# A decoder layer with a selective scan: the order of ScalarE's exponentials and scaled copies within a round

**Profile.** How to read it: one execution, slowest core, us unless ns; L and a number is a source line. 1 busy time by engine, 2 the same in 40 slices (tenths; PEclk the granted TensorE clock), 3 DMA queues, 4 the chain that set the end, 5 groups by cost and what they waited for, 6 DMA issues and landing times.

```text
span 4145.7 us, 88951 instructions
## 1 busy us (share of the span) xinstructions
PE 3833.1 (92%) x24432; PEld 2868.2 (69%) x24432; DVE 3229.9 (78%) x4138; ACT 3094.4 (75%) x5465; POOL 2860.1 (69%) x2237
## 2 busy tenths in 40 slices
PE   6888999989999899998999999999999989999885
PEld 4665678866788668875688666886678866888542
DVE  6996589974999659995799848997599974999522
ACT  6996599945999459983799647995599945999311
POOL 5996189952999339982599817996289952999300
PEclk9999999999999999999999989999999999999997
DMA  4112044431445214442244413444144431444255
GB/s 143 53 53 69 13 137 152 152 114 36 145 152 156 80 57 153 152 139 67 93 153 151 136 46 112 153 152 129 37 130 152 152 108 51 144 153 140 69 177 178
DMA packets 199259, 480.60 MB, mean 116 GB/s; under 512 B 40336, under 2 KB 43152, under 8 KB 182544
## 3 DMA queue, kind: packets, MB, share of 16 engines
q1 hardware_dynamic: 186640, 435.93, 33.3%
q0 software_dynamic: 12416, 42.21, 3.0%
HBM read 407.73 MB, written 61.93 MB: 113 GB/s over the span
## 4 chain that ended last, share of the span: by engine, by line
PE 62%; issue 13%; DVE 8%; POOL 7%; ACT 6%; DMA 1%; DVEq 1%; POOLq 0%; ACTq 0%; SPq 0%
PE ps L589 13%; PE ps L578 12%; PE ps L498 11%; PE ps L481 10%; POOL hC L1424 6%; PE ps L515 6%; DVE hs L1230 4%; PE ps L740 3%; ACT v_tok L914 2%; PE ps L728 1%; PE ps L490 1%; DMA xg<-xs_dram 1%; PE ps L537 1%; ACT dA L874 1%; DVE pG L1116 1%
## 5 line engine op out<-in xcount | busy, mean ns | idle before, releaser
L1424 POOL TENSOR_TENSOR hC<-hs,c_bc 128x512 f32<-128x512 f32 x2048 | 2547.4, 1307 | 173.2 <-DVE hs L1230 153.6
L1230 DVE TENSOR_TENSOR_SCAN hs<-dA,ps 128x512 f32<-128x512 f32 x2048 | 2359.2, 1202 | 104.5 <-PE ps L589 60.3
L914 ACT ACTIVATE v_tok<-x1T,b_tok 128x512 f32<-128x512 f32 x2048 | 1408.3, 713 | 52.0 <-PE ps L589 48.2
L874 ACT ACTIVATE dA<-dtT,a_neg 128x508 f32<-128x508 f32 x2048 | 1402.0, 709 | 21.2 <-issue 13.4
L578 PE MATMUL ps<-ident,hC 128*128 128x128 f32 x8192 | 1245.4, 275 | 47.8 <-POOL hC L1424 13.4
L589 PEld LDWEIGHTS ps<-ident,v_tok 128*128 128x128 f32 x8192 | 968.7, 141 | 461.5 <-issue 291.1
L589 PE MATMUL ps<-ident,v_tok 128*128 128x128 f32 x8192 | 1244.8, 275 | 46.2 <-DVE hs L1230 30.7
L578 PEld LDWEIGHTS ps<-ident,hC 128*128 128x128 f32 x8192 | 943.2, 140 | 121.1 <-POOL hC L1424 115.7
L498 PE MATMUL ps<-w_gu,x2T 128*128 128x512 f32 x1216 | 622.8, 612 | 0.8 <-DVE acc L1126 0.8
L1438 POOL TENSOR_TENSOR v_tok<-alibi,negm 128x2048 f32<-128x2048 f32 x32 | 144.7, 4522 | 376.3 <-DVE hs L1283 310.4
L515 PE MATMUL ps<-w_down,hT 128*128 128x512 f32 x548 | 287.2, 613 | 10.8 <-ACT hT L848 8.0
(11 more groups left out here) (162 smaller groups left out, 3034.4 us busy)
## 6 DMA issues: line engine op xcount, KB each, us to landing
c_bc<-c_dram SPq DMA_DIRECT2D x512, 256.0 KB, 3.4
w_gu<-in_gu SPq DMA_DIRECT2D x128, 1024.0 KB, 7.0
w_down<-in_down SPq DMA_DIRECT2D x118, 512.0 KB, 3.9
xg<-xs_dram SPq DMA_DIRECT2D x120, 260.0 KB, 3.9
ys_dram<-pbc SPq DMA_DIRECT2D x110, 256.0 KB, 3.4
x_raw<-in_x SPq DMA_DIRECT2D x8, 1024.0 KB, 7.8
dA<-in_ctx SPq DMA_DIRECT2D x8, 1024.0 KB, 5.4
uT<-k_one SPq DMA_DIRECT2D x128, 64.0 KB, 2.0
```

Of the source, the lines that this page charges most:

```text
L874: act_fn(dA[:, c, :, 1:P], dtT[:, c, :].rearrange("p (b t) -> p b t", b=GB)[:, :, 1:P], ACT.Exp, scale=a_neg[:, c, bass.ds(n, 1)]).then_in ...
L914: act_fn(v_tok[:, slot, b, :], u_tok[:, b, :], ACT.Copy, scale=b_tok[:, b, bass.ds(n, 1)]).then_inc(v_act, 1)
L1230: v.tensor_tensor_scan(hs[:, c, :], dA[:, c, :, :].rearrange("p b t -> p (b t)"), bank(4 + (DC * j + c) % 3), 0.0, ALU.mult, ALU.add).then ...
L1424: g_.tensor_tensor(hC[:, c, :], hs[:, c, :], c_bc[:, j % AHEAD, :], ALU.mult).then_inc(hc_done, 1)
```

**Old kernel.**

- median of three runs: 4150.27 us (4144.43 to 4152.18)
- the profiled execution: 4147.38 us, span 4145.7 us
- busy: TensorE, VectorE, ScalarE, GpSimd: 3833.1, 3229.9, 3094.4, 2860.1 us
- chain that ended last: PE 62%, issue 13%, DVE 8%, POOL 7%, ACT 6%
- exponentials of dA (L874): 2048, busy 1402.0 us
- scaled copies (L914): 2048, busy 1408.3 us
- scans (L1230): 2048, busy 2359.2 us

**Computes.**

```python
# 1: selective scan, 64 states for each channel
delta, B_ssm, C_ssm = split(xn @ x_proj_w.T)        # xn: layer norm of x
delta = softplus(delta @ dt_proj_w.T + dt_proj_b)
def step(h, inp):
    dt, b, xt, c = inp
    dA = exp(dt[:, :, None] * A)
    h = dA * h + dt[:, :, None] * b[:, None, :] * xt[:, :, None]
    y = einsum('bdn,bn->bd', h, c)
# out: (y + xn * D_param) @ out_proj_w.T
# 2: cross attention, 16 heads on 4 key/value heads, with ALiBi
# 3: a shared expert and the top 2 of 8 experts: silu(gate) * up, then down
```

**Patch.** The four scaled copies of a round move within ScalarE's order. Before, they stand behind the exponentials as none, two, one, one; after, as none, none, two, two. So the order of a round goes from E0 E1 S0 S1 E2 S2 E3 S3 to E0 E1 E2 S0 S1 E3 S2 S3. All waits, buffers and operations are kept.

```diff
                 exps(i, n, c)
                 if not last:
-                    for b in ((), (0, 1), (2,), (3,))[c]:
+                    for b in ((), (), (0, 1), (2, 3))[c]:
                         scale_u(i, n + 1, (j + 1) % 2, b)
```

**Predicted.** The prediction took engines as nearly level, ScalarE almost full, and the chain of waits mostly over TensorE. 0.18 us over 105 tiles gave 19 us, 4150 + 19 = 4169 us; it predicted 4168 us, 4146 to 4186 us.

**After the run.** New time over old: 1.0047, so close to no change.

With the change the kernel takes 4169.8 us (median of 6 runs, 4166.2 to 4178.17) against 4151.23 us before it (median of 6, 4136.27 to 4156.34): a ratio of 1.0047 with a 95% interval of [1.0032, 1.0062]. It is slower by 18.6 us. The profiled execution's span goes from 4145.7 to 4164.5 us, 18.8 us more.

A forecast was written before the change was run, and what follows sets the result against it.

The forecast's parts named there:

- the third exponential would wait: In a tile's last round, the third exponential must wait for scan 2 of the round before, leaving ScalarE idle 0.8 us.
- the copy of hT would be 0.18 us late, whole on the path: In a tile's last round, hT's copy starts at about 1334.20 instead of 1334.02, delaying the down matmul's weight load.
- the 19 us forecast: Loss of 0.18 us a tile over 105 tiles, 15 in each of 7 groups, added to 4150 us.
- a late copy of v might add 0.15 us a tile: Next round's last scaled copy slips 0.8 us, to just where TensorE's fourth transpose needs it; where late, total 4185 us.
- The 88 waits for v: TensorE transposes listed as already waiting for v before the change, cited beside the slip of the last scaled copy.
- the harm lies in the last round alone: Third exponential waits in a tile's last round; where it does not, hT and tanh work comes sooner, up to 0.1 us a tile.
- the total would show it: Whole kernel predicted at 4168 us; chances: slower 0.62, within 0.2% 0.26, faster 0.12.

**Why the prediction was right, and which of its steps were not.**

**The main cause.** The kernel became slower, 4169.8 against 4151.2 us, because ScalarE's copy of hT comes 0.2 us later in each expert tile and the down matmul on TensorE waits for it. Counted in one tile from the start of slot 10's scan (the third of the tile's third round), the copy starts 3.10 us after it instead of 2.90, the matmul 3.60 instead of 3.41, and the period of a tile grew from 20.75 to 20.94 us. The weight load of that matmul waited for hT 40.5 us over the 105 tiles instead of 22.3 us. With the change kept and only the copy of hT put ahead of the two scaled copies, the kernel took 4148.9 us (ratio 0.9998, 0.9988 to 1.0008) at 20.71 us a tile. With the order of before and only that copy put 0.61 us later, the period grew by 0.61 us and the kernel took 4202.4 us.

**That the third exponential would wait: right, its size was off.** The prediction had ScalarE idle for 0.8 us, because dA may be overwritten only when the scan behind VectorE's gate products is done. It measured 0.52 us. ScalarE came to that exponential later against the scans than it had before: in the trace before, the two exponentials ahead of it ended their 0.61 us steps 0.45 us past the start of slot 10's scan (1331.57 against 1331.12), after the change about 0.6 us past it (1336.28 plus two steps of 0.61, against 1336.87). The rest of the gap to 0.8 us is counting: the scan's end at 1332.34 is 0.77 us past 1331.57, and after the change 1338.12 is 0.62 us past 1337.50, of which the profile calls 0.52 us idle. ScalarE did not pass the wait by, though the copies of v behind it were free to run: it stood idle in 98 of the 105 tiles, 53.5 us in all. The Trainium skill says so in "TensorE: Matmul & The Clock Gate", in the section "Architectural detail: the array is 16× 32×32, not 1× 128×128": the queues of ScalarE and VectorE are strictly first in, first out. The trace agrees, with those 53.5 us.

**That the copy of hT would be 0.18 us late, whole on the path: right.** It is 0.20 us, and the period shows 0.19 us. The sum took 105 tiles. The scan stages of the seven groups grew by 22.1 us, against the 19 us forecast. With the new order in the last round of each tile alone they grew by 17.7 us. Both kernels took 16.9 or 16.8 us more from a group's first copy of hT in a tile to its last; ahead of the first one it is 5.3 us against 0.9 us. So some 4 us come from the new order in a group's first seven rounds, which the prediction left out.

**That a late copy of v might add 0.15 us a tile: not in this kernel, but nearly.** The prediction had the last copy of v of the next round slip by 0.8 us, to just where TensorE's fourth transpose needs it. Counted from slot 10's scan it did slip by about 0.8 us, but TensorE's load, itself held back by the later hT, still came 0.23 us behind its end (0.85 us before the change), so it did not wait. The 88 waits for v that the prediction took as a sign of it were misread: 84 of them are a gap of 0.29 us at another transpose, whose copy had been ready for 5.1 us. The term is real once hT is out of the way. With the new order and hT first, this load waits 0.24 us for v in 98 of the 105 tiles, as much as it had waited for hT before, and the period is 20.71 us. With the order of before in the tile's last round as well, hardly any of either wait is left (7.8 us for hT, none for v), the period falls to about 20.6 us and the kernel takes 4136.5 us.

**That the harm lies in the last round alone: wrong as a rule.** The prediction had the wait there only, and had the other rounds as neutral or slightly better. With the order of before in that round and the new order in the other three, the kernel took 4176.6 us, not the time of before. The wait had moved to the tile's second round, to the scan that follows VectorE's copy of x2T (61.2 us in the 105 tiles), and the copy of hT was late again. Putting it one instruction sooner in that kernel gave 4136.5 us. What the prediction missed is ScalarE's small reserve. A tile holds 32 instructions at 0.61 us, a tanh at 0.36 us and a copy of hT at 0.26 us (steps from start to start), 20.1 us in a period of 20.75. Before the change most of the rest was a wait ahead of hT already: in slot 9 ScalarE stood for TensorE before the first copy of v, 44.8 us in the 105 tiles. The new order removed that wait, which the prediction did not mention, and put a longer one in its place. At both places tried, the tile's last round and its second, about half a microsecond of waiting made the copy of hT late; other places were not tried.

**That the total would show it: right for this kernel, partly by luck.** The stages grew by 22.1 us and the rest of the span shrank by 3.3 us. That the total, 18.6 us, comes so near the forecast 19 us is luck: the 4 us of the first rounds and these 3.3 us, neither of them forecast, nearly cancel. With the new order in the last round alone, the stages grew by 17.7 us but the rest shrank by 9.5 us; one stretch of attention took 160.9 instead of 165.9 us, at a granted clock of 0.94 instead of 0.90. That kernel lost only 6 us (4155.4 us against 4149.4). Why its clock was higher stays open.

**What to carry to other kernels.**

When instructions move within one engine's order, look for the instruction among them that another engine waits for soonest, here a copy of 0.36 us in each tile, and count how far each wait ahead of it pushes it; the wait's own length and the engine's total matter less. An operation moved forward gains nothing if nobody waited for it, and it brings its own dependency forward to the head of a queue where ready work stands behind it. If the costly consumer is known, move its producer directly: that one move took 4176.6 us to 4136.5 us.

**What the runs showed of the hardware that was not expected.**

- Changes of the order of instructions that leave the work alone also moved the stretches that they do not touch: the time outside the scan stages of groups 1 to 7 was between 1814.7 and 1827.2 us in seven traces of the same work. The same stretch between two scan stages took 165.9 us at a granted TensorE clock of 0.90 in one and 160.9 us at 0.94 in another. A difference of 0.2% in the total is therefore better read from the period of the stage, which in the kernel before repeats to 0.01 us (20.75 or 20.76 us) over most of a group's tiles.
- The chain that ended last put TensorE at 62% before and 42% after, and GpSimd at 7% before and 17% after, though busy times moved by less than 10 us. Here 0.19 us a tile went with a chain that runs over other engines, so its shares say little about the cause.
- The profile's list of waits named a copy of v for 84 gaps of 0.29 us that had nothing to do with it: the copy had ended 5.1 us earlier, and the same gap stands there in the other tiles too. A wait is shown only if the thing waited for ended just before it, as the copy of hT did (0.11 us before its weight load).
- ScalarE's exponentials and scaled copies last 0.71 us but start 0.61 us apart. The Trainium skill, "ScalarE: Activation LUTs", section "What ACT_TABLE_LOAD costs", has back-to-back activations overlap by about 93 ns, and the trace agrees with about 0.1 us.
